# Third composing steps on other output tiles, a copied middle tap, other places for idle products and weight loads

### Which function is being tuned?

```
def cond(x, style):                       # for each of the two blocks
    for i, typ in enumerate(('same', 'upsample', 'same', 'downsample')):
        s = style @ mod_w[i].T + mod_b[i]
        w = SCALE * weights[i] * s[:, None, :, None]
        w = w * rsqrt(sum(w * w, (2, 3)) + EPS)[:, :, None, None]   # one filter per sample
        x = conv(typ, x, w) + biases[i]
    return x

x = x + (silu(c @ w_gate.T) * (c @ w_up.T)) @ w_down.T    # c = cond0(x, style)
x = x + unpermute(gelu(permute(cond1(x, style)) @ up) @ down)
```

### What does the change do?

- The third step (`st` 2) forms its output from two 128-row tiles with one product each, where the second tile took two products that were summed. The weights of the tiles are laid out anew.
- The 32 rows of the middle tap come from one product on a new tile `h2c`, which ScalarE fills with two copies of 64 rows per half (`middle_taps`), out of `h2b` and `h2a`. `keep` at `st` 2 has four operations, where it had three, and reads the middle tap last.
- The two last products of block 0's first step are put side by side on TensorE's columns, as two other pairs are, and both first steps come before both of them.
- Of the idle products, four stand behind the first sums, where one stood behind the second lifts and one behind the style sums.
- The sync engine issues the taps of block 0 ahead of the weight pieces: first half, piece 0, second half, pieces 1 and 2. On ScalarE the casts of pieces 0 and 1 stand between and behind the copies for block 1, and the cast of piece 2 behind the edge rows.

```diff
-LIFT3B = LIFT3A + 5 * CH
-LIFT_COLS = LIFT3B + 8 * CH
+LIFT3B = LIFT3A + J * CH
+LIFT3C = LIFT3B + J * CH
+LIFT_COLS = LIFT3C + CH
...
+            h2c = sb("h2c", [P, TOK], F32, early)
...
@@ step
-                MM(a[:, 0:HN], lift3b[L][:, 0:P], h2b[:, half], start=True, stop=True)
-                MM(a[:, HN:2 * HN], lift3a[L][:, 0:P], h2a[:, half], start=True, stop=False)
-                MM(a[:, HN:2 * HN], lift3b[L][:, P:2 * P], h2b[:, half], start=False, stop=True)
-        SIDE_BY_SIDE = ((0, 2), (1, 0))
+                MM(a[:, 0:HN], lift3b[L], h2b[:, half], start=True, stop=True)
+                MM(a[:, HN:2 * HN], lift3a[L], h2a[:, half], start=True, stop=True)
+        SIDE_BY_SIDE = ((0, 0), (0, 2), (1, 0))
@@ step_end
-                last = MM(b[own, 0:HN], lift3a[L][:, P:P + CH], h2a[:, half], start=True, stop=True)
+                pe.wait_ge(sems[L].middle, 2 * (hh + 1))
+                last = MM(b[own, 0:HN], lift3c[L], h2c[:, half], start=True, stop=True)
@@ keep
             if st == 1:
                 dve.wait_ge(layer_factors, L + 1)
+                if L == 1:
+                    dve.wait_ge(S.middle, 2 * (hh + 1))
...
-                     2: ((h3[:, 0, :], a, 0, full), (h3[:, 1, :], a, HN, full), (h3[0:CH, 2, :], b, 0, own))}[st]
+                     2: ((h3[:, 1, :], a, HN, full), (h3[:, 0, :], a, 0, full), (h3[0:CH, 2, :], a, HN, slice(0, CH)),
+                         (h3[0:CH, 1, :], b, 0, own))}[st]
             for dst, src, at, r in tiles:
+                if st == 2 and src is b:
+                    dve.wait_ge(X.outer, hh + 1)
...
+                    if at == HN and r == full:
+                        last.then_inc(X.outer, 1)
...
+        def middle_taps(act, L, hh):
+            half = slice(hh * HN, (hh + 1) * HN)
+            act.wait_ge(sems[L].kept, 3 + hh)
+            for own, src in ((slice(0, P // 2), h2b), (slice(P // 2, P), h2a)):
+                nc.scalar.activation(h2c[own, half], src[own, half], ACT.Copy).then_inc(sems[L].middle, 1)
@@ sync
-                for c in range(RAWS):
-                    load_piece(sp, c)
                 for hh in range(2):
                     shift_taps(sp, 0, hh)
+                    for c in ((0,), range(1, RAWS))[hh]:
+                        load_piece(sp, c)
@@ tensor
                 first_sums(pe, bank[6])
+                keep_warm(WARM_UPS[2])
                 second_lifts(pe, 0)
                 second_lifts(pe, 1)
-                keep_warm(WARM_UPS[2])
                 style_sums(pe, bank[5])
-                keep_warm(WARM_UPS[3])
-                step(pe, 0, 0)
-                step_end(pe, 0, 0)
+                for do in step, step_end:
+                    for hh in range(2):
+                        do(pe, 0, hh)
                 last_second_lifts(pe)
-                step(pe, 0, 1)
-                step_end(pe, 0, 1)
                 step(pe, 0, 2)
@@ scalar
                 widen(act, 0)
+                middle_taps(act, 0, 0)
+                middle_taps(act, 0, 1)
                 group_factors(act)
...
-                for c in range(UBUFS):
+                middle_taps(act, 1, 0)
+                piece_high(act, 0)
+                middle_taps(act, 1, 1)
+                for c in range(1, UBUFS - 1):
                     piece_high(act, c)
                 rows_by_act(act, 0)
+                piece_high(act, UBUFS - 1)
                 z_high_parts(act, 0)
...
-WARM_UPS = (6, 3, 1, 1)
+WARM_UPS = (6, 3, 4)
...
-        lift3b = lift3[3:, :, :8].copy()
-        lift3b[0, :, 4:] = 0
+        lift3c = np.zeros((J, CH, CH), f)
+        for at, la in enumerate((3, 4, 2)):
+            lift3c[at] = lift3[la, :, 4]
...
-        lifts[L, :, LIFT3A:LIFT3B] = lift3[:4, :, 4:].reshape(P, 5 * CH)
-        lifts[L, :, LIFT3B:LIFT_COLS] = lift3b.reshape(P, 8 * CH)
+        lifts[L, :, LIFT3A:LIFT3B] = lift3[:4, :, (8, 5, 6, 7)].reshape(P, J * CH)
+        lifts[L, :, LIFT3B:LIFT3C] = lift3[3:, :, 0:4].reshape(P, J * CH)
+        lifts[L, :, LIFT3C:LIFT_COLS] = lift3c.reshape(P, CH)
```

More of the change, by code:

```diff
@@ L140, in __init__ @@
         self.kept = sem("kept")
+        self.middle = sem("middle")
+        self.outer = sem("outer")
         self.taps_in = [sem(f"taps_in{hh}") for hh in range(2)]
@@ L316, in build @@
         lift3a = [t[:, LIFT3A:LIFT3B] for t in lifts]
-        lift3b = [t[:, LIFT3B:LIFT_COLS] for t in lifts]
+        lift3b = [t[:, LIFT3B:LIFT3C] for t in lifts]
+        lift3c = [t[:, LIFT3C:LIFT_COLS] for t in lifts]
         h = sb("h", [P, 4, TOK])
```

### What does the profiler show before the change?

The page is one execution under the profiler, slowest core; times in us unless marked ns, Lnnn a source line. Parts: engine busy times, 40 slices in busy tenths (PEclk is TensorE's granted clock), DMA queues, the critical chain, the costliest instruction groups (busy, mean ns, idle before and its releaser), DMA issues.

```text
span 172.8 us, 2505 instructions; the slowest of 8 cores (169.7 to 172.8 us)
## 1 busy us (share of the span) xinstructions
PE 166.2 (96%) x940; PEld 136.1 (79%) x940; DVE 76.2 (44%) x187; ACT 54.6 (32%) x101; POOL 72.4 (42%) x81
## 2 busy tenths in 40 slices
PE   7999999999999999999999999999999999999980
PEld 7988777989788888888888888888888899967410
DVE  7826379256504430404040943404354474583540
ACT  4116369305115314327131323010600000617640
POOL 5935840029924385381625627960020000260063
PEclk9999999999999999999999999999999999999997
DMA  2898968934599975315050000000026416462023
GB/s 81 154 259 211 295 222 229 253 125 137 152 231 312 241 251 185 113 69 186 0 182 0 0 0 0 4 0 0 0 92 179 120 44 168 131 165 82 0 98 145
DMA packets 15243, 22.10 MB, mean 128 GB/s; under 512 B 1952, under 2 KB 10656, under 8 KB 14976
## 3 DMA queue, kind: packets, MB, share of 16 engines
q1 hardware_dynamic: 10912, 13.07, 27.0%
q10 hardware_dynamic: 3680, 6.78, 12.9%
q0 software_dynamic: 640, 2.10, 3.7%
HBM read 14.87 MB, written 3.15 MB: 104 GB/s over the span
## 4 chain that ended last, share of the span: by engine, by line
PE 93%; DVE 1%; ACT 1%; POOL 1%; issue 1%; POOLq 1%
PE bank L1027 16%; PE bank L1026 16%; PE bank L1025 16%; PE bank L946 11%; PE bank L1275 5%; PE bank L752 4%; PE bank L1137 3%; PE bank L1290 2%; PE bank L649 2%; PE bank L650 2%; PE bank L423 2%; PE bank L644 1%; ACT z_hi L967 1%; PE bank L1306 1%; POOL out_y L1129 1%; PE bank L658 1%
## 5 line engine op out<-in xcount | busy, mean ns | idle before, releaser
L1021 POOL TENSOR_TENSOR u_lo<-raw,u_hi 128x1024 fp32r<-128x1024 f32 (+1 forms) x11 | 25.8, 2346 | 44.1 <-ACT d_hi L1015 30.0
L1025 PE MATMUL bank<-z_hi,u_hi 128*128 128x512 f32 x80 | 31.1, 389 | 0.0
L1026 PE MATMUL bank<-z_lo,u_hi 128*128 128x512 f32 x80 | 31.1, 389 | 0.0
L1027 PE MATMUL bank<-z_hi,u_lo 128*128 128x512 f32 x80 | 31.1, 389 | 0.0
L1442 DVE TENSOR_TENSOR hid<-hid,bank 128x512 f32<-128x512 f32 (+1 forms) x11 | 7.6, 687 | 47.3 <-PE bank L1027 47.3
L946 PE MATMUL bank<-taps,xin 128*126 128x128 f32 (+1 forms) x192 | 23.4, 275 | 0.0
L946 PEld LDWEIGHTS bank<-taps,xin 128*126 128x126 f32 (+1 forms) x192 | 22.4, 190 | 0.7 <-issue 0.4
L1359 ACT ACTIVATE hid<-bank 128x512 f32<-128x512 f32 (+1 forms) x11 | 6.6, 598 | 38.1 <-PE bank L1027 33.5
L1026 PEld LDWEIGHTS bank<-z_lo,u_hi 128*128 128x128 f32 x80 | 15.0, 188 | 3.1
L1025 PEld LDWEIGHTS bank<-z_hi,u_hi 128*128 128x128 f32 x80 | 15.0, 188 | 3.1
L1027 PEld LDWEIGHTS bank<-z_hi,u_lo 128*128 128x128 f32 x80 | 15.0, 188 | 3.1
(11 more groups left out here) (178 smaller groups left out, 248.9 us busy)
## 6 DMA issues: line engine op xcount, KB each, us to landing
raw<-in_gu ACTq DMA_DIRECT2D x7, 512.0 KB, 4.0
raw<-in_dn ACTq DMA_DIRECT2D x7, 256.0 KB, 4.5
raw<-in_gu SPq DMA_DIRECT2D x3, 512.0 KB, 7.5
taps<-taps SPq DMA_DIRECT2D x8, 192.0 KB, 3.5
taps<-taps SPq DMA_DIRECT2D x4, 288.0 KB, 3.5
xin<-in_xc SPq DMA_DIRECT2D x1, 1024.0 KB, 9.6
res<-in_xr SPq DMA_DIRECT2D x1, 1024.0 KB, 6.8
x_rows<-res SPq DMA_DIRECT2D x4, 256.0 KB, 2.3
```

What stands on the lines that cost most here:

```text
L1021: last = G.tensor_tensor(low, src, high.bitcast(F32), ALU.subtract)
L1025: MM(dst, a_hi, b_hi, start=first, stop=False)
L1026: MM(dst, a_hi, b_lo, start=False, stop=False)
L1027: return MM(dst, a_lo, b_hi, start=False, stop=final)
```

### How fast was the old version?

| | |
|---|---|
| time, median of 3 runs | 175.23 us (174.98 to 178.0) |
| the profiled execution's own time | 174.66 us |
| its span, slowest core | 172.8 us (cores 169.7 to 172.8) |
| TensorE busy | 166.2 us, 96% of the span |
| VectorE, ScalarE, GpSimd busy | 76.2, 54.6, 72.4 us |
| mean granted clock of the cores | 0.992 to 1.000 |
| share of TensorE in the chain that ended last | 93% |

### Did it help?

The kernel now needs 4.0% more time.

| | before | after |
|---|---|---|
| time, median | 175.10 us (174.57 to 178.0, 4 runs) | 182.68 us (180.22 to 184.38, 4 runs) |
| ratio | | 1.0396, 95% interval 1.0262 to 1.0531: slower |
| profiled execution: own time, slowest core's span | 174.66, 172.8 us | 184.38, 182.6 us |
| spans of the cores | 169.7 to 172.8 us | 170.8 to 182.6 us |

A forecast was written before the change was run, and what follows sets the result against it. It took TensorE, busy 96% of the span, as the bound: 175.2 - 0.9 (products dropped and added) - 1.9 (earlier full pace) + 0.2 (charged against) = 172.6 us, 8 times in 10 between 170.8 and 175.2.

The forecast's parts named there:

- TensorE bounds the kernel, the chain stays on it.: Whole kernel: TensorE busy 96% of the span, chain of waits on it from the first products to the main matmuls.
- "Full pace from about 9 us instead", 1.9 us saved.: Early products before the second lifts: four idle products in a row bring full pace from about 9, not 13.9 us; 1.9 us.
- "Piece 1 lands near 36 us", with 0.2 us charged for all that stands against the change.: Weight piece 1, issued behind the taps, lands near 36 us, its cast ahead of the edge rows; 0.2 us charged.
- A hold-up of 3 us was priced at 3 us.: Edge rows and first gate matmul: piece 1 near 40 us holds them up by 3 us, giving 177.5 us.
- Each third step drops a product, 1.7 us in all.: Third steps ahead of the first gate matmul: one 128x256 product of 0.43 us dropped, four times, 1.7 us.
- The taps gain bandwidth.: Transfers of block 0's taps, issued ahead of the weight pieces: they gain bandwidth; no size of its own given.
- The strongest way to the other side: Pace rises no earlier, piece 1 lands near 40 us, edge rows and first gate matmul held up 3 us: 177.5 us.

### Why was the prediction wrong?

The main cause: the weight pieces now wait for the composed taps, and on a part of the cores (called late cores here) the composing itself now runs at half pace until 20.8 us, where it was 13.9 us. Each makes the other worse. By TensorE's front I mean the idle products and the order of the first steps and their end products. With the pieces put back ahead of the taps the kernel took 177.3 us, with the front put back 177.0 us, with both 175.7 us, against 182.7 us as changed and 175.1 us before. So by the medians late pieces cost 1.2 us with the old front and 5.4 us with the new one; the new front costs 1.6 us with early pieces and 5.7 us with late ones. Of the 7.0 us between both undone and the changed kernel, 4.2 us appear only when both are there. These shares are rough: the changed kernel and the one with the pieces put back ran four times each, and the latter spread from 174.7 to 178.2 us, so its 1.6 us is not clear of the scatter. That both parts matter is clear of it: the changed kernel stands at 1.0396 of before (1.0262 to 1.0531), with the front put back at 1.0086 (1.0037 to 1.0135), with both at 1.0026 (0.9983 to 1.0069).

In the slowest core of the profiled execution (184.4 us, the longest of four) it adds up. Its first gate product is 10.25 us later than on the slowest core before (56.85 against 46.60 us): the first convolution 3.6 us later, 0.7 us of waiting for the second half of the taps before the third convolution group, 3.1 us of waiting for the edge rows, and 2.9 us for 27 products behind that wait at a granted clock of 0.54 (1.62 and 4.81 us where core 3 took 0.93 and 2.65 us). Its span is 9.8 us longer. Core 3, with the same late pace, a wait of 1.6 us and no dip, is 5.2 us late.

Point by point:

- *TensorE bounds the kernel, the chain stays on it.* True before (93% of the chain); with the change the chain of the slowest core goes through a 9.31 us landing, ScalarE's cast and the edge rows.
- *"Full pace from about 9 us instead", 1.9 us saved.* This is one of the two steps that failed. It took one core's profile for all. In the trace before, six cores had full pace by about 6 us and had nothing to gain; two, the slowest among them, had it at 13.9 us. With the change two cores had it at 20.8 us. On those, four idle products (2.0 us for 8 instructions) did not bring full pace ahead of the thin second lifts (the twelve 64-column products that prepare the second step), and they push everything behind them back. With the idle products alone put back, late cores started the first convolution at 30.9 us instead of 34.2 us. The new order of the first steps adds to it: it leaves TensorE waiting 0.7 us for VectorE ahead of the second step, and with this gap filled or avoided the first convolution started at 32.5 to 32.9 us. The Trainium skill, "TensorE: Matmul & The Clock Gate", Part 1, says that the half rate is the default state and that sustained activity releases it, and that the number of slow products varies from run to run with the phase at the kernel's start. The traces agree with the second: zero to five of eight cores were late in ten profiled executions of before, the changed kernel and its edits. They do not bear out the first on the late cores: TensorE was busy for 12.86 of the 12.9 us from 1.0 to 13.9 us before, at half pace all the while, and the idle products that were moved ahead brought the rise no sooner. Why a core is early or late no run here shows.
- *"Piece 1 lands near 36 us", with 0.2 us charged for all that stands against the change.* The other failed step, by size. The cast of piece 1 began at 37.1 to 38.4 us on the six cores with early pace, and at 43.7 and 45.9 us on the late ones. The edge rows then stood behind it everywhere and TensorE waited 1.6 to 3.1 us. The prediction looked at slack for GpSimd, where there was some, and named the place of the cast, but took the landing for a time on the clock. It is a time counted from the end of composing: whatever delays that, delays the piece. With the edge rows written ahead of that cast the wait was gone and the kernel took 178.9 us (174.0 to 182.1, 4 runs). Its profiled execution had five late cores, while the three with early pace had the first gate product at 43.5 to 45.1 us, where the early ones of before had it at 43.9 to 45.6 us.
- *A hold-up of 3 us was priced at 3 us.* The price of a wait was taken as its length, and this too was wrong. Behind a wait the granted clock fell to 0.54, and the wait of 3.1 us cost 6.0 us. The Trainium skill, "TensorE: Matmul & The Clock Gate", section "HAM oscillation", tells of matmuls that run throttled behind a wait for a transfer; this trace agrees, but not by one length: a wait of 1.95 us was followed by a dip in the kernel with the front put back, and waits of 2.4 and 1.6 us on other cores of this execution were not.
- *Each third step drops a product, 1.7 us in all.* The products are gone and the time isn't. With only the third steps and ScalarE's order left of the change the kernel took 175.7 us, ratio 1.0026 (0.9983 to 1.0069). The copies on ScalarE stand ahead of the group factors (scale tables that GpSimd works on), GpSimd's next diagonal of scale factors starts at 22.9 us instead of 20.9 us on a late core, and TensorE waits 0.7 us for it and 0.5 us for the second block's copied tap. These 1.2 us take back nearly all of the 1.3 us (three products of 0.43 us) that are saved ahead of the first convolution. That the place of the copies is what delays the diagonal is read from the order of the program and was not tried by itself.
- *The taps gain bandwidth.* Right for the half that is issued first, wrong for the other. Before, five cores waited over 0.5 us for the taps ahead of the first convolution (up to 2.0 us), and with the change none did: the last transfer of the first half landed in 3.0 us (core 0), where it took 6.0 us (core 1 before). The first convolution starts at 27.6 to 27.8 us on all six cores with early pace, where it was 27.9 to 29.6 us. It was lost again at the edge rows. The second half has piece 0 beside it, and its transfers took 5.8 to 6.5 us on core 0, where on core 1 before all but the 64 KB ones took 3.7 to 4.1 us. Cores 1 and 7, where they took 6.5 to 7.7 us, waited 1.1 and 1.3 us for them ahead of the third convolution group, and the slowest core 0.7 us. Every run with the pieces behind the taps has this wait on two to six cores (0.3 to 1.5 us), and no run with the pieces ahead of them has it.
- *The strongest way to the other side: no earlier pace, piece 1 near 40 us, a hold-up of 3 us, 177.5 us.* This names one half of what came, and its 3 us is what the slowest core waited (3.1 us), though the cast of piece 1 began at 45.9 us there. It left out that the pace could come later than before (3.6 us at the first convolution) and that the products behind a wait could run at half the clock (2.9 us).

### What carries over to other kernels?

A transfer with a long lead should not be queued behind work whose end varies from core to core: before, the pieces were loaded in a stretch in which the transfer engines are otherwise idle, and their landing did not depend on TensorE's pace. When the time is that of the slowest of several cores, read every core ahead of the sum, above all the early stretch where each comes to full pace in its own way. And a product saved on the busiest engine is worth nothing if what feeds the next step comes later by as much.

### What did the runs show of the hardware?

- Within one execution, the same first instructions ran at full pace from about 6 us on some cores and at half pace until 13.9 us on others (TensorE busy over 90% since 1 us). The durations are those of the 1.2 GHz level (0.85 us for a pair of products that takes 0.43 us later), while the column of the granted clock reads 1.00 in that stretch; only the durations show it.
- Where the late rise falls depends on what TensorE did before: 13.9 us with the old front, near 14 us with a gap of 0.7 us alone, 17 us with four idle products ahead of the thin lifts, 20.8 us with both.
- Behind a wait of 3.1 us the granted clock was 0.54 for 6.5 us, and 24 products took 4.81 us instead of 2.65 us; behind 1.6 us (core 3) they took 2.65 us. The length of the wait alone does not decide it: a wait of 2.4 us had no dip behind it, one of 1.95 us in another kernel had one.
- Transfers of 64 to 288 KB within SBUF landed in 3.0 to 3.6 us when they were queued ahead of weight piece 0 (first half of the taps, core 0) and in 5.8 to 6.5 us with weight piece 0 in flight (second half, same core).
- In the slowest core piece 1 (768 KB) took 9.31 us to land from the issue of its second part, at 36.57 us, with the second half of the taps, piece 2 and 1 MB of residual in flight.
